# Fused group norm and attention block on one core: preparation work moved between engines and waits split in the first batch

## What was changed

- Centring of the second half of batch 0, and all four parts of r, go from VectorE to GpSimd; the row terms of r are first copied from PSUM into a new tile `relw_q`. Centring of the first half of batch 1 goes from GpSimd to VectorE.
- TensorE's fillers (`keep_busy`) between the variance and A are gone, and one of three fillers ahead of the first score tile.
- The first score tile waits for each part of z and u where it is used, instead of for all of them. The semaphore `prep_read` becomes four.
- In step 0 of the first batch, TensorE makes chunk 2 of u and the mean of batch 1; the variance comes in step 1. VectorE's share moves alike.
- The load of batch 1 is issued once the weights and the relative positions have landed, not once batch 0 has.
- In step 0 of every other batch, the split of the sums comes ahead of that of the transposed tile, on ScalarE and on VectorE.

```diff
-SLOTS = {"first": {0: [("mean", 1), ("u", 2), ("var", 1)], 1: [("u", 3)], ...
+SLOTS = {"first": {0: [("u", 2), ("mean", 1)], 1: [("var", 1), ("u", 3)], ...
...
+        relw_q = sb("relw_q", [P, KC, W])
...
 # SyncE
-            sp.wait_ge(x_first[0][1], 16)
+            sp.wait_ge(wqk_in, 32)
+            sp.wait_ge(rel_in, 64)
             for k in range(KC):
                 sp.dma_start(front[:, 1, k], x_dram[1, :, k]).then_inc(x_first[1][k], 16)
...
 # TensorE, score_tile
                     if first and s == 0:
-                        pe.wait_ge(z_lo_done[k], normalised(0))
-                    if s % TH == 0:
+                        pe.wait_ge(z_hi_done, KC + k + 1)
+                        pe.wait_ge(u_hi_done, k + 1)
+                    elif s % TH == 0:
                         pe.wait_ge(u_ready, b * 4 + 2 * (s // TH) + k + 1)
                     for w, m in ((u_hi, z_hi), (u_hi, z_lo), (u_lo, z_hi)):
+                        if first and s == 0 and m is z_lo:
+                            pe.wait_ge(z_lo_done[k], normalised(0))
+                        if first and s == 0 and w is u_lo:
+                            pe.wait_ge(u_ready, k + 1)
...
             group_stat(0, ("var", 0), "ahead")
-            keep_busy(5)
             prepare_a()
             prepare_bias()
-            pe.wait_ge(prep_read, 1)
+            pe.wait_ge(a_split, 1)
             u_chunk(0, 0, 0, 0, "ahead", 0)
             u_chunk(0, 0, 0, 1, "ahead", 0)
             prepare_v()
-            keep_busy(3)
+            keep_busy(2)
             batch(0, 0, "first")
...
 # ScalarE, batch
-                    turned_high(b, s)
                     if s == 0 and not last:
                         part_high(b, b + 2 if part_of == "middle" else B - 1)
+                    turned_high(b, s)
...
 # VectorE, first_batch
                     if s == 0:
+                        stage_read_out(0, 0, "first", 0)
                         between(0, 1, "first")
                         read_mean(0, 1, "first")
+                        centre(0, 1, 1, 0, "first")
+                    if s == 1:
+                        read_var(0, 1, "first")
                     if s not in (0, 4, 7):
                         turn(0, s - 1, True)
...
                     invert(0, s)
-                    if s == 0:
-                        for m in range(KC):
-                            prepare_r(m, 1)
...
-                    stage_read_out(0, s, "first", 0, ("u",))
-                    if s == 0:
-                        read_var(0, 1, "first")
+                    if s > 0:
+                        stage_read_out(0, s, "first", 0, ("u",))
...
 # VectorE, batch
                     row_max(b, s)
-                    turned_low(b, s)
                     if s == 0 and not last:
                         part_low(b)
+                    turned_low(b, s)
...
 # VectorE, ahead of the first batch
             read_var(0, 0, "ahead")
-            centre(0, 0, 0, 1, "ahead")
             invert_root()
...
             prepare_bias()
-            prepare_r(0, 0)
             scale_half(0, 1)
             scale_half(1, 1)
             u_add(0, 0, "ahead", 0)
             z_low_half(0, 1, 3)
-            prepare_r(1, 0)
+            u_low(0)
+            u_add(0, 1, "ahead", 0)
             z_low_half(1, 1, 4)
-            u_add(0, 1, "ahead", 0)
-            u_low(0)
             u_low(1)
...
 # GpSimd
+            def prepare_r(m, n):
+                pool.wait_ge(bias_read, 3)
+                rows = relw_q[:, m, n * (W // 2):(n + 1) * (W // 2)]
+                pool.tensor_tensor(r_bias[:, m, n * HALF:(n + 1) * HALF].rearrange("p (w h) -> p w h", h=H),
+                                   rows.unsqueeze(2).to_broadcast([P, W // 2, H]),
+                                   relh_kb[:, m, :].unsqueeze(1).to_broadcast([P, W // 2, H]), ALU.add).then_inc(r_done, 1)
...
                 if part_of == "first":
-                    for k in range(KC):
-                        centre(b, 1, 1, part_of, k)
+                    centre(b, 1, 1, part_of)
                     scale_z(b, 1, 1, part_of)
...
             prepare()
+            centre(0, 0, 0, "ahead")
+            for m in range(KC):
+                prepare_r(m, 0)
+            pool.wait_ge(u_hi_done, 1)
+            for m in range(KC):
+                prepare_r(m, 1)
             batch(0, 0, "first")
```

More of the change, by code:

```diff
@@ L23 @@
           4: [("v", 2)], 5: [("u", 0)], 6: [("u", 1)], 7: [("v", 3)]}
-SLOTS = {"first": {0: [("mean", 1), ("u", 2), ("var", 1)], 1: [("u", 3)], 2: [("v", 0)], 3: [("v", 1)], 4: [("v", 2)],
+SLOTS = {"first": {0: [("u", 2), ("mean", 1)], 1: [("var", 1), ("u", 3)], 2: [("v", 0)], 3: [("v", 1)], 4: [("v", 2)],
                    5: [("u", 0)], 6: [("u", 1), ("both", 2)], 7: [("v", 3)]},
@@ L167, in attention_block @@
         prep_hi = sem("prep_hi")
-        prep_read = sem("prep_read")
+        a_split = sem("a_split")
+        bias_read = sem("bias_read")
+        r_done = sem("r_done")
+        wv_split = sem("wv_split")
         sum_done = sem("sum_done")
@@ L409, in v_chunk @@
                 if part_of == "first" and c == 0:
-                    pe.wait_ge(prep_read, 8)
+                    pe.wait_ge(wv_split, 1)
+                    pe.wait_ge(bias_read, 3)
                 stage_bank(stage_use(b, ("v", c), part_of))
@@ L693, in _, with split_a, split_wv @@
         def _(dve):
-            def prepare_low(n, dst_lo, dst_hi, src):
-                dve.wait_ge(prep_hi, n + 1)
-                dve.tensor_tensor(whole(dst_lo[:]), src, whole(dst_hi[:]).bitcast(F32), ALU.subtract).then_inc(prep_read, 1)
+            def split_a():
+                dve.wait_ge(prep_hi, 1)
+                dve.tensor_tensor(whole(at_lo[:]), scores[0][:, 0:HALF], whole(at_hi[:]).bitcast(F32), ALU.subtract).then_inc(a_split, 1)
+            def split_wv():
+                dve.wait_ge(prep_hi, 2)
+                dve.tensor_tensor(whole(wvt_lo[:]), sums[:, 0, :], whole(wvt_hi[:]).bitcast(F32), ALU.subtract).then_inc(wv_split, 1)
             relq = sums[:, 1, P:P + KC * (H + W)].rearrange("p (k x) -> p k x", k=KC)
@@ L701, in prepare_bias @@
                 dve.wait_ge(prep_mm, 2)
-                dve.tensor_copy(kb_sb[:], sums[:, 1, 0:KC]).then_inc(prep_read, 1)
-                dve.wait_ge(prep_read, 2)
+                dve.tensor_copy(kb_sb[:], sums[:, 1, 0:KC]).then_inc(bias_read, 1)
+                dve.tensor_copy(relw_q[:], relq[:, :, H:]).then_inc(bias_read, 1)
+                dve.wait_ge(bias_read, 2)
                 dve.tensor_tensor(relh_kb[:], relq[:, :, 0:H], kb_sb[:].unsqueeze(2).to_broadcast([P, KC, H]),
[L706 to L714, removed]
+                                  ALU.add).then_inc(bias_read, 1)
             def sum_x(nb, z):
@@ L804, in u_add @@
                 dve.wait_ge(u_mm, b * 4 + c + 1)
-                if part_of == "ahead":
-                    dve.wait_ge(prep_read, 4 + m)
-                else:
+                if part_of != "ahead":
                     dve.wait_ge(u_ready, b * 4 + c - 1)
-                if part_of == "first" and c >= 2:
-                    dve.wait_ge(prep_read, 6 + m)
+                if part_of == "ahead" or part_of == "first" and c >= 2:
+                    dve.wait_ge(r_done, c + 1)
                 dve.tensor_tensor(tiled(u_sum[:, c % 2, :]), natural(bank_of(("u", c), part_of, side)[:]),
@@ L907, in first_batch @@
                         centre(0, 2, 0, 0, "first")
-                    stage_read_out(0, s, "first", 0, ("u",))
-                    if s == 0:
-                        read_var(0, 1, "first")
+                    if s > 0:
+                        stage_read_out(0, s, "first", 0, ("u",))
                     if s == 1:
-                        prepare_low(1, wvt_lo, wvt_hi, sums[:, 0, :])
+                        split_wv()
+                    if s == 3:
+                        dve.wait_ge(const_ready, 7)
+                        dve.tensor_copy(share_r[:], share[:]).then_inc(share_done, 1)
                     if s == 2:
@@ L959, in _ @@
             scale_half(1, 0)
-            prepare_low(0, at_lo, at_hi, scores[0][:, 0:HALF])
+            split_a()
             z_low_half(0, 0, 1)
@@ L968, in _ @@
             z_low_half(0, 1, 3)
-            prepare_r(1, 0)
+            u_low(0)
+            u_add(0, 1, "ahead", 0)
             z_low_half(1, 1, 4)
-            u_add(0, 1, "ahead", 0)
-            u_low(0)
             u_low(1)
             local_stats(1, 0)
-            dve.wait_ge(const_ready, 7)
-            dve.tensor_copy(share_r[:], share[:]).then_inc(share_done, 1)
             local_stats(1, 1)
```

## The computation

```python
def _gn(v, G=16, eps=1e-5):          # the last axis is split in 16 groups
    g = v.reshape(B_, H_, W_, G, C_ // G)
    m = jnp.mean(g, axis=(1, 2, 4), keepdims=True)
    s = jnp.var(g, axis=(1, 2, 4), keepdims=True)
    return ((g - m) / jnp.sqrt(s + eps)).reshape(v.shape)

xf = _gn(x).reshape(b, c, n)
q = einsum('oc,bcn->bon', Wq, xf) + bq[None, :, None]
k = einsum('oc,bcn->bon', Wk, xf) + bk[None, :, None]
v = einsum('oc,bcn->bon', Wv, xf) + bv[None, :, None]
content_content = einsum('bci,bcj->bij', q, k)
rel = (rel_h + rel_w).reshape(c, n)
content_position = einsum('cp,bcj->bpj', rel, q)
attention = softmax(content_content + content_position, axis=-1)
out = x + einsum('bcj,bij->bci', v, attention).reshape(b, c, w, h)
```

## Baseline

| what | value |
|---|---|
| median of 3 runs | 1791.01 us (1788.91 to 1793.12) |
| the profiled execution: its own time | 1790.25 us |
| its span in the trace | 1788.4 us |
| TensorE busy | 1776.0 us, 99% |
| VectorE busy | 1451.9 us, 81% |
| ScalarE busy | 1126.7 us, 63% |
| GpSimd busy | 557.3 us, 31% |
| chain of work that ended last | TensorE 97%, VectorE 2% |

### One profiled run, no edit

One profiled execution on the slowest core, in us unless ns is written; L12 is line 12 of the kernel. 1 busy time (PEld: TensorE's weight loads), 2 busy tenths in 40 slices (PEclk: granted clock), 3 DMA queues, 4 the chain that ended last, 5 costly groups with the idle time before them and its releaser, 6 DMA issues.

```text
span 1788.4 us, 25292 instructions
## 1 busy us (share of the span) xinstructions
PE 1776.0 (99%) x8600; PEld 1499.3 (84%) x8600; DVE 1451.9 (81%) x1659; ACT 1126.7 (63%) x1442; POOL 557.3 (31%) x323
## 2 busy tenths in 40 slices
PE   8999999999999999999999999999999999999999
PEld 6788888888888888888888888888888888888888
DVE  8888887888888888878888788888888887888766
ACT  4666666666666666666666666666666666666654
POOL 3323333133332233332333313333223333133310
PEclk9999999999999999999999999999999999999999
DMA  3555545555455554465554555544555545455445
GB/s 117 138 141 131 135 117 147 129 135 147 117 129 137 144 141 129 110 154 135 129 138 119 142 129 138 151 113 126 144 145 133 130 114 155 129 130 122 124 106 130
DMA packets 121078, 236.07 MB, mean 132 GB/s; under 512 B 14048, under 2 KB 14816, under 8 KB 121056
## 3 DMA queue, kind: packets, MB, share of 16 engines
q1 hardware_dynamic: 119968, 235.19, 51.5%
q10 hardware_dynamic: 1088, 0.59, 0.1%
HBM read 67.96 MB, written 33.55 MB: 57 GB/s over the span
## 4 chain that ended last, share of the span: by engine, by line
PE 97%; DVE 2%; ACT 0%; issue 0%; DMA 0%; DVEq 0%
PE scores L436 38%; PE sums L458 13%; PE sums L460 13%; PE sums L459 13%; PE stage L419 3%; PE stage L418 3%; PE stage L417 3%; PE stage L402 3%; PE stage L404 3%; PE stage L403 3%; DVE neg_max L850 0%; DVE local L732 0%; ACT probs L611 0%; DVE blocks L845 0%; PE scores L496 0%
## 5 line engine op out<-in xcount | busy, mean ns | idle before, releaser
L850 DVE TENSOR_REDUCE neg_max<-scores 128x1 f32<-128x1024 f32 x256 | 312.6, 1221 | 175.7 <-PE scores L436 175.6
L611 ACT ACTIVATE probs<-scores,neg_max 128x1024 f32<-128x1024 f32 x256 | 285.7, 1116 | 203.6 <-DVE neg_max L850 201.9
L845 DVE STREAM_TRANSPOSE blocks<-probs 128x1024 f32<-128x1024 f32 x256 | 317.4, 1240 | 98.1 <-ACT probs L617 91.1
L458 PE MATMUL sums<-pt_hi,v_hi 128*128 128x512 f32 x1008 | 392.4, 389 | 0.1
L459 PE MATMUL sums<-pt_lo,v_hi 128*128 128x512 f32 x1008 | 392.2, 389 | 0.0
L460 PE MATMUL sums<-pt_hi,v_lo 128*128 128x512 f32 x1008 | 392.1, 389 | 0.0
L1036 POOL TENSOR_TENSOR u_lo<-u_sum,u_hi 128x512 fp32r<-128x512 f32 x126 | 163.3, 1296 | 724.0 <-ACT u_hi L578 724.0
L835 DVE TENSOR_TENSOR pt_lo<-pt_raw,pt_hi 128x1024 fp32r<-128x1024 f32 x252 | 343.3, 1362 | 19.9 <-ACT pt_hi L604 19.9
L617 ACT ACTIVATE probs<-probs,row_inv 128x1024 f32<-128x1024 f32 x256 | 295.1, 1153 | 87.4 <-DVE row_inv L855 87.4
L436 PE MATMUL scores<-z_hi,u_hi 128*128 128x512 f32 x1024 | 320.6, 394 | 2.2 <-DVE u_lo L821 2.2
L436 PE MATMUL scores<-z_lo,u_hi 128*128 128x512 f32 x1024 | 316.9, 390 | 0.0
(11 more groups left out here) (93 smaller groups left out, 2241.8 us busy)
## 6 DMA issues: line engine op xcount, KB each, us to landing
pt_raw<-blocks SPq DMA_DIRECT2D x512, 256.0 KB, 4.7
resid<-in_x SPq DMA_DIRECT2D x64, 512.0 KB, 5.1
out<-resid SPq DMA_DIRECT2D x63, 512.0 KB, 5.2
front<-in_x SPq DMA_DIRECT2D x30, 1024.0 KB, 4.7
front<-in_x SPq DMA_DIRECT2D x4, 512.0 KB, 5.1
out<-resid SPq DMA_DIRECT2D x4, 128.0 KB, 2.0
wq_sb<-in_L_conv_Wq ACTq DMA_DIRECT2D x1, 256.0 KB, 3.3
wk_sb<-in_L_conv_Wk ACTq DMA_DIRECT2D x1, 256.0 KB, 3.8
```

The costliest lines, as they stand in the source:

```text
L458: pe.matmul(sums[:, c, :], v_hi[:, t, w], pt_hi[:, slot, j, :], start=(t == 0), stop=False)
L611: act.activation(probs[:, s % 2, :].rearrange("p (q t r) -> p q t r", q=QUADS, r=Q32), scores[s % 2][:].rearrange("p (t r q) -> p q t r", ...
L845: dve.transpose(blocks[:, slot, :, :, at], probs[:, s % 2, :].rearrange("p (q t r) -> p q t r", q=QUADS, r=Q32)).then_inc(turned, 1)
L850: dve.tensor_reduce(neg_max[:, s % 2:s % 2 + 1], scores[s % 2][:], AX.X, ALU.max, negate=True).then_inc(max_done, 1)
```

## Timing with the edit

The kernel needs nearly the same time, 0.16% less.

| | before | after |
|---|---|---|
| median of 17 executions | 1790.63 us | 1787.43 us |
| fastest to slowest | 1788.68 to 1793.12 | 1787.11 to 1789.27 |
| the profiled execution: time, span | 1790.25, 1788.4 | 1787.40, 1785.6 |

The ratio is 0.9984, with a 95% interval of 0.9977 to 0.999. The change makes the kernel faster by about 3 us. Of the 17 executions after, 16 lie within 0.7 us of the fastest, where those before spread over 4.4 us.

The account below looks back on a forecast made before the run. TensorE was taken to bound the kernel, busy 1776.0 of 1788.4 us. Head 2.6, wait 1.2 and clock 0.8 sum to 4.6 us, so 1791.0 - 4.6 = 1786.4 us, in a range of 1783.0 to 1790.0 us.

Parts of the forecast that it names:

- the head: Work ahead of and in the first batch: 3.3 us at the second tile, of which perhaps 2.6 us gets through.
- the clock: Granted clock right behind the split-sums wait at the start of batch 1: 0.8 us gained, half of about 1.7 us.
- TensorE bounds the kernel, so only what leaves the first 75 us counts: Whole kernel: TensorE is busy 1776.0 of 1788.4 us, its waits in the first 75 us; only time leaving the head counts.
- The first score tile starts some 3 us sooner: Head: the first tile no longer waits for the last low part, some 3 us sooner, which alone buys little.
- The work ahead of and in the first batch gives 2.6 us: Head: 1.2 + 2.1 = 3.3 us at the second tile, of which VectorE lets perhaps 2.6 us through.
- Its statistics of batch 1 then end about 1.2 us sooner: VectorE in the head: with the second centring and r gone, its statistics end about 1.2 us sooner than at 24.96 us.
- The second tile starts 0.7 us behind the statistics instead of 2.8: First batch: only the mean stands ahead of the second tile, not mean, chunk and variance; a gain of 2.1 us.
- VectorE, nearly full, lets only part of a head start through: VectorE through the first batch: of 3.3 us at the second tile, perhaps 2.6 us gets through.
- The wait for the split sums shrinks by 1.2 us: Start of batch 1: TensorE's 1.8 us wait, behind a split of 1.21 us, shrinks by 1.2 us with the order turned.
- The clock behind that wait costs 1.7 us, counted at half: Behind the split-sums wait the clock averaged 0.83 over 10 us; with a shorter wait it may not fall, counted 0.8 us.
- In later batches the order gives nothing: Later batches: the sums come in time, so turning the order there gives nothing.
- The way to the other side: Head: GpSimd too late beside busy VectorE, or TensorE's clock falls without fillers; 1792.5 us; slower by over 0.2% given 0.07.

## Review

### Why the prediction was half right: a shorter wait and fewer slow stretches gave the gain, the head nearly none

The kernel went from 1790.63 to 1787.43 us, 3.2 us faster. In the fastest executions, where the clock is disturbed least, it went from 1788.60 to 1787.11 us, 1.5 us faster, and the main cause of that is the turned order at the start of the second batch. There TensorE waits for the sums of a later batch, split in a high and a low part, to make its statistics. VectorE had split a transposed tile (1.2 us) ahead of them. With the sums first, the wait fell from 1.77 to 0.63 us. With that order alone in the kernel before, nothing else changed, the fastest execution was 1787.39 us: 1.2 us of the 1.5.

The other 1.7 us of the median are put down to TensorE's clock, as fewer executions are disturbed: 14 of 17 executions of the changed kernel lie within 0.5 us of its fastest, and 15 of 71 of the kernel before within 0.5 us of theirs. What brought that about stays open. The turned order alone took 2.75 us off the median (1787.69 us) and the rest of the change without that order 1.75 us (1788.69 us), together more than the whole change did, so the medians do not divide it among the parts.

The forecast was 1786.4 us, 4.6 us less than the 1791.0 us known then. The measured time lies 1.0 us above it and inside its range. That is in part luck, as two errors offset each other: of its terms the head was 2.3 us too high and the clock 0.9 us too low. The ratio of 0.9984 is a gain of 0.16%, which falls under "within 0.2%", given a chance of 0.33, and not under "faster by over 0.2%", given 0.60.

**TensorE bounds the kernel, so only what leaves the first 75 us counts.** Right. From 100 to 1700 us TensorE is busy all the time in both traces, and what moved at 72 us moved the end.

**The first score tile starts some 3 us sooner.** It started 1.7 us sooner (21.08 to 19.39 us), and as the prediction said, that bought nothing.

**The work ahead of and in the first batch gives 2.6 us.** Wrong: it gives about 0.3 us. With the whole change but its turned order, the fastest execution took 1788.31 us, against 1788.60 before. The parts of that work (the moved jobs, the split waits, the fillers, the order of the load) were not tried one by one. The step that failed is "Its statistics of batch 1 then end about 1.2 us sooner", VectorE's pass over the second batch's input. They ended 1.1 us later, at 26.08 us. The prediction subtracted from VectorE the jobs that left it, and did not add what GpSimd's work does to VectorE's. A step on 16 columns (a part of the inverse root) took 1.36 us instead of 0.17, ending when GpSimd's centring ended (10.56 + 1.36 = 11.92, and 8.73 + 3.16 = 11.89). A pair of scalings took 2.14 us instead of 1.28, and a low part of u 1.56 instead of 0.69. Only operations with two inputs in SBUF were hit. A reciprocal with one input, between them, took its 0.25 us, and a sum of a PSUM bank and r took 0.68 us beside GpSimd as before. The Trainium skill says the same in "SBUF — State Buffer", section "Who interferes with whom": a VectorE instruction with two SBUF inputs contends with a GpSimd instruction that reads SBUF, and the order of issue decides who blocks. The trace agrees, both ways: GpSimd's centring, which started 0.05 us after one of VectorE's, took 3.16 us, and 2.15 us at 80.79 us with no such operation of VectorE beside it.

With GpSimd's jobs left out of the changed kernel, so that half of batch 0 stays uncentred and r is a constant, those operations had their plain times, the statistics ended at 22.79 us, and the fastest execution took 1784.09 us, 3.0 us under that of the changed kernel. Handing the jobs over was thus worth 2.2 us at the statistics (24.96 to 22.79 us). The 1.2 us forecast had the centring in it, and not the two parts of r ahead of the statistics. Having GpSimd do them cost 3.3 us (22.79 to 26.08), 3.1 of them by stretching. With the same jobs back on VectorE in the changed kernel, the fastest execution took 1786.80 us against 1787.11: for the whole kernel it makes little difference which of the two engines does them.

**The second tile starts 0.7 us behind the statistics instead of 2.8.** It started 0.5 us behind them (26.08 to 26.60 us). But calling that 2.1 us of gain was too much. The chunk of u moved into the wait for the statistics, which is a gain. The variance only moved behind the second tile. So the third tile, which started 7.0 us behind the statistics before (24.96 to 31.98), started 5.65 us behind them after, a gain of 1.4 us. Less the 1.1 us of later statistics, 0.25 us was left, and 0.1 us at the end of the first batch.

**VectorE, nearly full, lets only part of a head start through.** Not so for a head start of its own. In the kernel without GpSimd's jobs the statistics ended 3.3 us sooner than in the changed kernel, and the split sums came 3.3 us sooner (71.37 to 68.06 us).

**The wait for the split sums shrinks by 1.2 us.** Right, 1.77 to 0.63. With the order turned on VectorE alone the wait was 0.66 us, so it is VectorE's half that does it.

**The clock behind that wait costs 1.7 us, counted at half.** In the two profiled executions it came back whole: 1.6 us. What it is worth in the median is about 3.2 - 1.2 - 0.3 = 1.7 us. That the shorter wait is what keeps the clock was not shown. With eight matmuls that nobody reads put between the first batch and the second in the kernel before, the wait was gone and the tile behind it ran at the full clock, but the executions still spread from 1788.54 to 1793.20 us with a median of 1791.26; in the one with a trace the clock fell twice further ahead. With the turned order alone, 8 of 11 executions were within 0.5 us of the fastest. But with the whole change except the turned order, and so the whole wait of 1.81 us, 7 of 11 were too, and with the order turned on VectorE alone in the kernel before, and so the short wait, only 4 of 11 were. Where the clock falls varies from one execution to the next, and why fewer executions of the changed kernel are hit stays open.

**In later batches the order gives nothing.** Right: TensorE has no other wait for the split sums there.

**The way to the other side**, GpSimd late beside a busy VectorE, did happen, with a twist: GpSimd was not late, it made VectorE late. VectorE's first sum with r started at 17.91 us, straight behind its scalings (15.85 + 2.14 us). This ate the head's gain and no more, as the gain of the turned order does not depend on the head. The other half of that case, that TensorE's clock falls in the head for want of fillers, is not borne out. It fell there once in a trace without them, from 15 to 21 us, with the second tile 0.1 us later for it, and twice in a trace with all of them, which put the split sums 2.2 us later.

### What to carry to other kernels

Before work goes from VectorE to GpSimd, look at what VectorE does at the same time: if its operations read two operands from SBUF, the move can take back what it gives, even through an operation of 16 columns (here 2.2 us given, 3.1 us taken). In a hand-off between stages, ask of each in-order engine whether something that nobody waits for yet stands ahead of what the bounding engine waits for; turning two calls was worth more here than a rebuilt head. Where the executions of one kernel differ by more than the effect that is sought, compare the fastest ones for the work, say apart what the medians add, and don't put a clock drop seen in one trace down to the wait beside it.

### What the runs showed of the hardware

- The granted clock fell in stretches of a few microseconds, and in three of the eight profiled executions the records of the first 100 us show it, each time at another place. In the kernel before it was 0.50 (1.2 GHz of 2.4) from 74 to 77 us, behind a wait of 1.77 us. In the changed kernel without its turned order it was 0.50 from 15 to 21 us, behind an idle stretch of 1.78 us. Other waits of that length were followed by no drop, such as the 1.81 us ahead of 72.94 us in that same execution. In the kernel before with eight more fillers it fell to 0.50 from 10 to 12 us too, where TensorE had been busy all of the 2 us before.
- A drop costs next to nothing where another engine sets the pace: in the changed kernel without its turned order, some 6 us of half clock moved the second tile from 26.60 to 26.68 us. In the kernel before, 3.4 us of it in a stretch that TensorE bounds cost 1.6 us.
- The clock in the records can miss a slow stretch. In the profiled execution of the changed kernel with GpSimd's jobs back on VectorE, these eight matmuls took 3.76 us (1.97 in the changed kernel), with a recorded clock of 1.00. Its timeline and its window:

```profile
11.05 3.76 PE L339 MATMUL scores<-wk_sb,wq_sb 128*128 128x256 f32 x8
```

```profile
12.00:14.00 2.00, 2.00 (x6) 1.59 (x5) 1.86 (x7) 0.97 (x1) 0.00 (x0) 1.00 0.72 257
```

  The Trainium skill warns of this in "TensorE: Matmul & The Clock Gate", section "Seeing it yourself": the trace's clock events have been observed to be unreliable. The trace agrees, 3.76 us against a recorded 1.00, and the time of the matmuls was the better witness.
